# Int8 attention on one core: the maxima's scale moved to ScalarE, and shorter waits ahead of a batch's first scores

### Which function is being tuned?

```python
def _attn(x, ctx, wq, wk, wv, wo, bo, dq, dk, dv, dw):
    q, k, v = x @ wq, ctx @ wk, ctx @ wv            # then split in 16 heads of 8
    sim = jnp.einsum('bhid,bhjd->bhij', _fq(q, dq, 128.0, 8), _fq(k, dk, 128.0, 8)) * SCALE
    attn = jax.nn.softmax(sim, axis=-1)
    out = jnp.einsum('bhij,bhjd->bhid', _fq(attn, dw, 0.0, 8), _fq(v, dv, 128.0, 8))
    return out @ wo + bo
...
h1 = _ln(x, ln1_g, ln1_b)
x = _attn(h1, h1, a1_wq, ...) + x                   # "a1", over itself: 256 keys
h2 = _ln(x, ln2_g, ln2_b)
x = _attn(h2, context, a2_wq, ...) + x              # "a2", over the context: 64 keys
```

### What does the change do?

In a1 the reduction writes the negated maxima itself, and ScalarE multiplies them by the score scale in an activation of 128x4 elements ahead of the unit's exponentials; it then waits on a semaphore for its own result. The VectorE multiplication is gone in a1 and stays in a2. In both attentions the first scores of a batch wait for the rounds up to and including the step in which the batch's own Q and K were made, and no longer for the V, G and T rounds after it.

```diff
@@ counts @@
-             keyed=NBATCH, raw_max=n, exped_half=n)
+             keyed=NBATCH, exped_half=n)
+    c["scaled_max" if layer.over_self else "raw_max"] = n
@@ PE, quant_scores @@
                 if u == 0:
-                    wait(pe, S["round_free"], B["round_free"] + L.rounds_before(p, t))
+                    wait(pe, S["round_free"], B["round_free"] + L.rounds_before(p, t - L.per_batch + 1))
@@ ScalarE, quant_exps @@
                 act.wait_ge(S["maxed"], B["maxed"] + n + 1)
+                if L.over_self:
+                    act.activation(neg_max[:, ring, 0:L.heads], neg_raw[:, ring, 0:L.heads], ACT.Copy, scale=score_scale[:, 0:1])\
+                       .then_inc(S["scaled_max"], 1)
                 used = "normed" if L.over_self else "rounded"
                 wait(act, S[used], B[used] + n - 3)
+                if L.over_self:
+                    act.wait_ge(S["scaled_max"], B["scaled_max"] + n + 1)
@@ VectorE, quant_maxima @@
-                dve.tensor_reduce(neg_raw[:, ring, 0:L.heads], src, AX.X, ALU.max).then_inc(S["raw_max"], 1)
-                dve.wait_ge(S["raw_max"], B["raw_max"] + n + 1)
-                biased, layer = (L.heads, 0) if L.over_self else (BIASED, 1)
-                dve.tensor_scalar(neg_max[:, ring, 0:biased], neg_raw[:, ring, 0:biased],
-                                  neg_scale[:, layer:layer + 1], None, ALU.mult).then_inc(S["maxed"], 1)
-                if not L.over_self:
+                if L.over_self:
+                    dve.tensor_reduce(neg_raw[:, ring, 0:L.heads], src, AX.X, ALU.max, negate=True)\
+                       .then_inc(S["maxed"], 1)
+                else:
+                    dve.tensor_reduce(neg_raw[:, ring, 0:L.heads], src, AX.X, ALU.max).then_inc(S["raw_max"], 1)
+                    dve.wait_ge(S["raw_max"], B["raw_max"] + n + 1)
+                    dve.tensor_scalar(neg_max[:, ring, 0:BIASED], neg_raw[:, ring, 0:BIASED], neg_scale[:, 1:2], None,
+                                      ALU.mult).then_inc(S["maxed"], 1)
```

### What did one profiled run look like?

The page is one execution under the profiler, slowest core; times in us unless marked ns, Lnnn a source line. Parts: engine busy times, 40 slices in busy tenths (PEclk is TensorE's granted clock), DMA queues, the critical chain, the costliest instruction groups (busy, mean ns, idle before and its releaser), DMA issues.

```text
span 1045.5 us, 23536 instructions
## 1 busy us (share of the span) xinstructions
PE 869.4 (83%) x8314; PEld 530.6 (51%) x8314; DVE 762.1 (73%) x1680; ACT 612.3 (59%) x1487; POOL 519.7 (50%) x1045
## 2 busy tenths in 40 slices
PE   3798988974555878998998899998988788888895
PEld 1344444443333545555755456565555466565664
DVE  4888888978775655665566766677476788989886
ACT  0877777858885213554355456664555566666674
POOL 2677777875553424763444556655344322323313
PEclk9999556555555989999999899999999999999998
DMA  9400000000000000000000010000000000000000
GB/s 263 154 1 2 0 0 1 2 1 0 1 2 1 1 0 1 2 2 2 1 2 2 24 25 22 24 23 14 2 1 2 1 1 2 2 12 0 10 2 21
DMA packets 23573, 16.39 MB, mean 16 GB/s; under 512 B 8744, under 2 KB 20400, under 8 KB 23344
## 3 DMA queue, kind: packets, MB, share of 16 engines
q1 hardware_dynamic: 23472, 15.06, 5.0%
HBM read 10.85 MB, written 1.05 MB: 11 GB/s over the span
## 4 chain that ended last, share of the span: by engine, by line
PE 50%; DVE 26%; ACT 10%; issue 8%; POOL 4%; DMA 1%; DVEq 1%; SPq 0%; ACTq 0%; POOLq 0%
ACT sb_E L1243 6%; PE ps_context L784 5%; DVE sb_neg_raw L1542 4%; PE ps_context L787 3%; PE ps_scores L860 3%; DVE sb_E L1970 3%; PE ps_scores L884 3%; DVE sb_inv_den L1785 2%; POOL sb_E L2267 2%; PE ps_scores L676 2%; PE ps_scores L737 2%; PE ps_scores L777 2%; PE ps_turned L1088 2%; DVE sb_neg_half L1753 2%; PE ps_turned L698 2%
## 5 line engine op out<-in xcount | busy, mean ns | idle before, releaser
L1243 ACT ACTIVATE sb_E<-ps_scores,sb_neg_max,sb_score_scale 128x256 f32<-128x256 f32 (+1 forms) x384 | 190.9, 515 | 60.0 <-DVE sb_neg_max L1545 59.6
L2267 POOL TENSOR_SCALAR sb_E<-sb_E,sb_inv_sum 128x256 f16<-128x256 f32 x256 | 123.5, 482 | 43.4 <-DVE sb_inv_sum L1582 25.3
L1496 ACT ACTIVATE sb_E<-ps_scores,sb_ff_bias 128x512 f32<-128x512 f32 x128 | 87.6, 688 | 66.6 <-PE ps_scores L1129 64.2
L1146 PE MATMUL ps_turned<-sb_moe_down,sb_E 128*128 128x128 f16 x512 | 92.6, 220 | 23.9 <-DVE sb_E L1970 23.8
L1970 DVE TENSOR_TENSOR sb_E<-sb_E 128x512 f16<-128x512 f32 x128 | 93.1, 745 | 23.4 <-ACT sb_E L1499 21.2
L1753 DVE TENSOR_REDUCE sb_neg_half<-ps_scores 128x16 f32<-128x1024 f32 x48 | 58.7, 1222 | 68.3 <-PE ps_scores L860 68.3
L1542 DVE TENSOR_REDUCE sb_neg_raw<-ps_scores 128x4 f32<-128x1024 f32 (+1 forms) x80 | 97.3, 1217 | 13.4 <-PE ps_scores L676 11.7
L1565 DVE TENSOR_REDUCE sb_neg_quad<-ps_scores 128x2 f32<-128x512 f32 (+1 forms) x96 | 64.5, 686 | 42.0 <-PE ps_scores L739 30.0
L1148 PE MATMUL ps_turned<-sb_moe_down,sb_E 128*128 128x128 f16 x512 | 92.1, 219 | 0.0
L1147 PE MATMUL ps_turned<-sb_moe_down,sb_E 128*128 128x128 f16 x512 | 92.1, 219 | 0.0
L2202 POOL TENSOR_SCALAR sb_veps<-sb_mv 128x2 f32<-128x2 f32 x72 | 17.4, 241 | 149.0 <-DVE sb_mv L1525 144.7
(11 more groups left out here) (285 smaller groups left out, 2260.5 us busy)
## 6 DMA issues: line engine op xcount, KB each, us to landing
sb_moe_up<-in_moe_up SPq DMA_DIRECT2D x1, 2048.0 KB
sb_KS<-sb_qk_parts SPq DMA_DIRECT2D x96, 16.0 KB, 1.8
sb_QS<-sb_qk_parts SPq DMA_DIRECT2D x96, 16.0 KB, 1.8
sb_rows<-in_rows SPq DMA_DIRECT2D x1, 1216.0 KB, 7.8
out_x<-sb_raw_context SPq DMA_DIRECT2D x8, 128.0 KB, 1.8
sb_X<-in_x SPq DMA_DIRECT2D x1, 768.0 KB, 9.9
sb_square<-in_square SPq DMA_DIRECT2D x1, 768.0 KB, 11.0
sb_ctxT<-in_ctxT SPq DMA_DIRECT2D x1, 512.0 KB, 11.2
```

The costliest lines, as they stand in the source:

```text
L1146: pe.matmul(dst, u_hi, hi, start=(first and i == 0), stop=False, skip_group_check=True)
L1243: last = act.activation(E[:, ring, head], SC[t % 2][:, head], ACT.Exp, bias=neg_max[:, ring, h:h + 1], scale=scale, accum_out=row_sum[:, r ...
L1496: last = act.activation(U_full[:, k % 4, :], banks[k % 4], ACT.Gelu, bias=bias, scale=1 / WEIGHT_SCALE)
L2267: last = pool.tensor_scalar(E16[:, ring, SEQ * h:SEQ * h + SEQ], E[:, ring, SEQ * h:SEQ * h + SEQ], inv_sum[:, ring, h:h + 1], HALF, ALU.m ...
```

### How long did it take before?

| | |
|---|---|
| time, median of 3 runs | 1045.59 us (1045.52 to 1046.74) |
| profiled execution | 1047.26 us, span in the trace 1045.5 us |
| PE busy | 869.4 us (83%) |
| VectorE (DVE) busy | 762.1 us (73%) |
| ScalarE (ACT) busy | 612.3 us (59%) |
| GpSimd (POOL) busy | 519.7 us (50%) |

### What was predicted before the run?

The prediction took the loop through VectorE (maxima, land, sums) and the rounds at batch starts to set the pace. Its terms summed as 1045.6 - 5 - 5 - 1 + 3 = 1037.6, say 1038 us, range 1031 to 1045.

### Faster or slower?

The edit hardly moved the run time (-0.49%).

| | before | after |
|---|---|---|
| median of 7 runs each | 1045.52 us (1042.36 to 1046.74) | 1041.16 us (1037.76 to 1042.77) |
| ratio of the times | | 0.9951, 95% interval 0.9929 to 0.9972 |
| span of the profiled execution | 1045.5 us | 1041.0 us |
| VectorE busy | 762.1 us | 748.6 us |
| ScalarE busy | 612.3 us | 628.9 us |

VectorE lost 13.5 us of work and ScalarE took on 16.6 us. The kernel gained 4.4 us.

A forecast was written before the change was run, and what follows sets the result against it.

The forecast's parts named there:

- The waits: Batch starts: scores' six waits for the hT eviction, 5.9 us, vanish; about 5 us gained, plus 1 us in second attention.
- VectorE's 0.27 us per unit: First attention, steps with extra VectorE work: about 0.2 us saved each, 24 x 0.2 = 5 us; nothing in steady steps.
- ScalarE's share: First attention, reduction-to-exponentials link: 0.30 to 0.38 us, losing about 0 to 3 us; gapless units pushed back 0.3 us, mostly into slack.
- The rival: ScalarE as pacemaker: 64 activations at 0.3 us add 19 us; 1058 us at worst, 1049 if half count; slower 0.10.

### Why the direction was right, and half of the sum was not

**Main cause.** The kernel is faster only because a batch's first scores no longer wait for the eviction of the transposed norm (hT), which they don't read. With that shorter wait alone the kernel took 1037.59 us beside 1044.33 us of the kernel before (ratio 0.9935, 0.9913 to 0.9958). The other half of the change, the scaling of the maxima on ScalarE, took part of it back: alone it made 1047.70 us beside the same 1044.33 us (ratio 1.0033, 1.0018 to 1.0047). The whole change made 1041.16 us against 1045.52 us (ratio 0.9951, 0.9929 to 0.9972). That interval overlaps the one of the shorter waits alone; that both together are slower than the waits alone is read from the traces, where the first attention (a1) takes 199.84 us against 196.78 us.

**How the sum came out.** The prediction said 1038 us, range 1031 to 1045: 6 us from the waits, 5 us from VectorE's freed time, 3 us lost on ScalarE. The runs give 7.9 us, 1.1 us and 4.1 us, together 4.9 us, where the spans of the two traces differ by 4.5 us and the medians by 4.4 us. The measured time lies inside the range partly by luck: the waits brought 1.9 us more than was counted, which covered part of the 5.1 us by which the scaling was off. The scaling half by itself went the other way than forecast.

**The waits: right, somewhat too small.** The prediction took 5 us in the first attention (a1) and 1 us in the second (a2) from the idle time that ended with the hT eviction. The trace with the shorter waits alone has a1, from its first maxima to a2's first, at 196.78 us against 203.14 us: 6.4 us. Ahead of a1's first maxima another 0.7 us went, since the very first scores no longer wait for hT either. In a2 it has 87.59 us against 88.44 us: 0.85 us. Together that is 7.9 us. The size is what a batch start shows: before, VectorE sat about 1.2 us idle for scores that PE held back; afterwards the scores start before the eviction, VectorE has no gap, and a steady batch takes 24.20 us and not 25.20 us. One full microsecond per batch reached the end of the stage, because the maxima, the rounds behind them and the exponentials all follow that point.

The count behind the prediction's 5 us was short. It read six waits of 5.9 us from a list of waits by releaser. The timelines show seven: the very first scores (0.64 us) and the first scores of batches 2 to 7, which all start right behind hT's eviction. Two of these the list puts down to something else, as here at batch 7 of the kernel before:

```profile
171.06 0.53 DVE L1619 TENSOR_SCALAR sb_hT<-ps_rounds,sb_cols 128x256 f32<-128x256 f32 x1
...
171.69 1.01 PE L676 MATMUL ps_scores<-sb_KBD,sb_QS 32*128 32x512 f16 x2 [1.02 <-ACT sb_E L1243]
...
172.74 1.23 DVE L1542 TENSOR_REDUCE sb_neg_raw<-ps_scores 128x4 f32<-128x1024 f32 x1 [1.15 <-PE ps_scores L676]
```

With the shorter waits alone the same scores start at 164.27 us, ahead of the eviction at 164.72 us, so it was hT that held them. The list counts the very first wait twice, for its weight load and its matmul.

**VectorE's 0.27 us per unit: wrong.** This is the step that failed. The prediction counted 0.2 us saved in each of 24 steps with extra VectorE work (norm, V, G, T, Q and K), 5 us in all. With the multiplication put back on VectorE without use, beside the whole change, a1 took 200.91 us against 199.84 us: the freed time is worth 1.1 us. The loop goes through VectorE and then through ScalarE, and time taken from VectorE turned into waiting. Between 50 and 210 us the multiplication put back made VectorE 11.7 us busier and its waits 12.5 us shorter: 2.7 us instead of 10.0 for the exponentials' sums, 7.2 us instead of 12.4 for the transposed weights. The prediction took the 44.2 us that ScalarE sat idle ahead of the exponentials to mean that the loop through VectorE sets the pace, and so that time taken off VectorE comes back in the steps with extra work. It also said that in the other steps VectorE waits for the sums anyway; in the kernel before it did so only 7 times between 50 and 215 us, for 2.1 us in all. Most of that waiting came with the change: over the whole of a1 it is 4.0 us before and 14.2 us after.

**ScalarE's share: mis-sized.** The prediction put the longer link at 0 to 3 us in all and let units with gapless exponentials be pushed back "mostly into slack". The link grew from 0.30 to 0.42 us, over the estimate of 0.30 to 0.38. Where the exponentials ran without a gap, in 39 of the 64 units of the kernel after, the 0.30 us activation and the wait for its result put 0.39 us between one unit and the next. Together, the new place of the scaling cost a1 4.1 us (200.91 us with VectorE's load kept, against 196.78 us with the shorter waits alone). So the move of the scaling is 4.13 - 1.07 = 3.06 us to the bad in a1, where the prediction had 2 us to the good. The loss is uneven, and why was not measured: of 3.06 us between the shorter waits alone and the whole change, 0.64 us fall to the first batch, 0.40 to the seventh and 1.17 to the eighth with the passage to a2, and only 0.17 us to each of the five in between.

**The rival: the right mechanism, too dear.** It had ScalarE as the pacemaker and 64 activations at 0.3 us for 19 us. With the activation added without use to the shorter waits, the multiplication on VectorE still ahead of it, the kernel took 1044.65 us, 7.1 us over the shorter waits alone and not 19. So ScalarE does not set the pace in all 64 units. The price in the change itself, 4.1 us, stayed below the 1044.33 - 1037.59 = 6.7 us that the waits brought, which is why the forecast of a faster kernel held.

The Trainium skill, "ScalarE: Activation LUTs", section "What ACT_TABLE_LOAD costs", gives an activation 186 ns plus 0.833 ns per element and about 93 ns for each pointer operand; for 4 elements and one such scale I estimate 0.28 us from it. The trace agrees nearly, with 0.298 us in the median of 64. The Trainium skill, "ScalarE: Activation LUTs", section "Table sets: the hidden batching unit", says that copies come with every table set. That agrees too: the new copies, between exponentials, brought no load, and a1 shows one table load, as before, of 1.28 us.

**What stays open.** How the shorter wait of a2 brings its 0.85 us was not followed in a timeline. How the 4.1 us divide between the longer link and the pushed-back units was not measured apart, and the scaling without its wait for its own result was not tried, since the exponentials read that result.

### What carries over to other kernels?

A wait that counts events in order often covers more than the data need; look for the one whose releaser made nothing that the waiter reads, and where the other engines then wait in turn, nearly its full length can come back (1.0 us of 1.05 here, per batch). A list of waits by releaser can miss some of them; the timeline shows which start right behind the event. Before moving a small operation off an engine with a high busy share, ask what that engine waits for once it is free: here, in a loop through two engines, the move gave back 1.1 us on one and cost 4.1 us on the other, where the new operation and the one that reads it took 0.39 us for an activation of 0.30 us. When two edits go together, try each alone: here one of them alone was 0.65% faster and the other alone 0.33% slower.

### What did the runs show of the hardware beyond that?

An activation of 128x4 elements with a scale read from a tile took no less than the ones of 64x64 elements without it: 0.298 us against 0.256 us. With a reader behind it on the same engine it held ScalarE for 0.39 us, where VectorE's multiplication of the same tile took 0.23 us and let the exponentials start 0.30 us behind the reduction.

PE's granted clock in a1 differed between the traces and did not show in the time of a batch. Stretches of the kernel after (us, PE busy, PEld, DVE, ACT, POOL, granted clock, DMA share, GB/s):

```profile
45.00:70.00 25.00, 21.22 (x160) 11.35 (x160) 20.51 (x40) 21.82 (x78) 20.63 (x44) 0.71 0.00 1
70.00:95.00 25.00, 23.97 (x160) 12.83 (x161) 20.82 (x38) 21.49 (x77) 19.42 (x40) 0.50 0.01 1
```

and of the kernel with the shorter waits alone:

```profile
70.00:95.00 25.00, 23.68 (x162) 12.57 (x161) 22.15 (x48) 19.03 (x67) 18.86 (x39) 1.00 0.00 1
```

The third batch, which begins at 69.85 and 68.56 us, took 24.32 us at 0.50 (the lower level, 1.2 GHz) and 24.39 us at 1.00 (2.4 GHz). The kernel before shows the same within one trace: its second and third batches took 25.11 and 25.44 us at 1.00, its fifth 25.25 us at 0.50. The clock does not set the pace of these batches at either level.
